# A selective-scan block: GpSimd takes two, four and two products with C in the three tiles of a step instead of four in each

**Trace summary.** One profiled execution on the slowest core, in us unless ns is written; L12 is line 12 of the kernel. 1 busy time (PEld: TensorE's weight loads), 2 busy tenths in 40 slices (PEclk: granted clock), 3 DMA queues, 4 the chain that ended last, 5 costly groups with the idle time before them and its releaser, 6 DMA issues.

```text
span 11237.5 us, 132464 instructions
## 1 busy us (share of the span) xinstructions
PE 8103.7 (72%) x25660; PEld 4277.1 (38%) x25660; DVE 9079.6 (81%) x7926; ACT 4890.9 (44%) x8334; POOL 8584.2 (76%) x4788
## 2 busy tenths in 40 slices
PE   5777777766677777776667777777666777777766
PEld 2333333344333333334433333333443333333344
DVE  6899999954689999995478999999547899998954
ACT  2444444442344444444234444444423444444442
POOL 3999999931399999993149999999313999999921
PEclk9899989986789989898678998899867899899986
DMA  3666666630266656653026655665302666666620
GB/s 93 181 185 184 186 188 186 184 82 5 81 184 185 183 178 189 187 182 78 6 86 182 187 181 174 190 186 182 79 5 84 184 187 183 187 189 181 185 59 9
DMA packets 701605, 1637.38 MB, mean 146 GB/s; under 512 B 188807, under 2 KB 204488, under 8 KB 700308
## 3 DMA queue, kind: packets, MB, share of 16 engines
q1 hardware_dynamic: 654068, 1594.44, 47.2%
q10 hardware_dynamic: 47104, 38.55, 1.2%
HBM read 1590.90 MB, written 41.75 MB: 145 GB/s over the span
## 4 chain that ended last, share of the span: by engine, by line
POOL 30%; issue 26%; PE 21%; DVE 13%; DMA 5%; SPq 2%; ACT 1%; POOLq 1%; DVEq 1%; ACTq 0%
POOL arena L491 14%; POOL arena L500 7%; PE ps L1195 6%; DMA arena<-bc_scratch 4%; DVE arena L887 4%; PE ps L1291 4%; DVE arena L898 3%; PE ps L1168 3%; POOL arena L484 2%; POOL arena L481 2%; SPq L390 2%; DVE xconv L872 2%; PE ps L1320 2%; POOL arena L479 2%; POOL arena L471 2%
## 5 line engine op out<-in xcount | busy, mean ns | idle before, releaser
L887 DVE TENSOR_TENSOR_SCAN arena<-ps,carry,arena 128x784 f32<-128x784 f32 x3072 | 5604.3, 1840 | 303.8 <-POOL arena L491 264.2
L491 POOL TENSOR_TENSOR arena<-arena 128x784 f32<-128x784 f32 x3072 | 5635.4, 1864 | 115.3 <-DMA arena<-bc_scratch 113.1
L1195 PE MATMUL ps<-arena,ident 128*128 128x392 f32 x12288 | 4997.0, 544 | 0.0
L637 ACT ACTIVATE ps<-arena,negA 128x784 f32<-128x784 f32 x3072 | 2814.3, 916 | 4154.1 <-DVE arena L887 3927.8
L1195 PEld LDWEIGHTS ps<-arena,ident 128*128 128x128 f32 x12288 | 2565.0, 213 | 1540.6 <-issue 511.2
L1187 PE MATMUL ps<-arena,sel 96*128 (+1 forms) x4608 | 1280.1, 363 | 2008.1 <-DVE arena L898 1729.3
L898 DVE TENSOR_TENSOR arena<-arena,ps 128x784 f32<-128x784 f32 x2304 | 2184.3, 948 | 389.2 <-PE ps L1187 388.3
L457 POOL TENSOR_TENSOR arena<-arena,neg_half 112x4 f32<-112x4 f32 (+1 forms) x176 | 204.9, 1180 | 1890.1 <-DVE arena L1001 1705.8
L1187 PEld LDWEIGHTS ps<-arena,sel 96*128 96x128 bf16 x4608 | 357.8, 101 | 3256.9 <-DVE arena L898 2554.2
L500 POOL TENSOR_TENSOR arena<-arena 128x784 f32<-128x784 f32 x768 | 1430.4, 1862 | 106.9 <-PE ps L1195 105.5
L479 POOL TENSOR_TENSOR arena<-arena 128x784 f32<-128x784 f32 x192 | 357.2, 1861 | 519.4 <-ACT arena L593 519.4
(11 more groups left out here) (141 smaller groups left out, 6262.4 us busy)
## 6 DMA issues: line engine op xcount, KB each, us to landing
arena<-bc_scratch SPq DMA_DIRECT2D x2560, 392.0 KB
arena<-bc_scratch SPq DMA_DIRECT2D x2560, 196.0 KB
bc_scratch<-arena ACTq DMA_DIRECT2D x64, 196.0 KB, 3.7
xconv<-in_x SPq DMA_DIRECT2D x8, 1176.0 KB, 13.3
xn_scratch<-arena SPq DMA_DIRECT2D x4, 2352.0 KB, 10.6
c_scratch<-arena ACTq DMA_DIRECT2D x64, 147.0 KB, 3.9
arena<-c_scratch ACTq DMA_DIRECT2D x64, 147.0 KB, 3.1
arena<-xn_scratch SPq DMA_DIRECT2D x4, 2352.0 KB, 13.4
```

What stands on the lines that cost most here:

```text
L491: pool.tensor_tensor(hb[:, (t * N + i) % HSLOTS, :], u[:, t, :], b_sb[:, j, :], ALU.mult).then_inc(dbx_ready, 1)
L637: act.activation(dA[i % 2], dt[:, t, :], ACT.Exp, scale=negA[:, k * UPS + t * N + i:k * UPS + t * N + i + 1]).then_inc(dA_ready, 1)
L887: dve.tensor_tensor_scan(here, dA[i % 2], here, carry[:, t * N + i:t * N + i + 1], ALU.mult, ALU.add).then_inc(h_ready, 1)
L1195: mm = pe.matmul(ps[:, y_bank + h, 0:RCH], ident[:], buf[:, h * RCH:(h + 1) * RCH], start=False, stop=False, skip_group_check=True)
```

**Timings so far.**

| | before |
|---|---|
| time, median of 3 | 11213.32 us (11207.93 to 11217.64) |
| the profiled execution's own time | 11239.32 us |
| its span in the profile | 11237.5 us |
| granted TensorE clock, mean | 0.857 |
| busy: TensorE / VectorE / ScalarE / GpSimd | 72% / 81% / 44% / 76% |
| scans on VectorE (L887) | 3072 |
| products with B on GpSimd (L491) | 3072 |
| products with C: VectorE (L898) / GpSimd (L500) | 2304 / 768 |

**Task.**

```python
# K_ = 4 directions, D_ = 192 channels, N_ = 16 states, L = 3136 positions, 8 images
def step(h, inp):
    xt, dtt, Bt, Ct = inp
    h = h * jnp.exp(dtt[..., None] * A) + (dtt * xt)[..., None] * Bt[:, :, None, :]
    return (h, jnp.einsum('bkdn,bkn->bkd', h, Ct))
_, ys = jax.lax.scan(step, h0, inps)
```

**Modification.** The positions that GpSimd multiplies with C, the same (1, 2, 9, 10) in each tile before, are now given for each tile: units 1 and 2 in tiles 0 and 2, units 1, 2, 9 and 10 in tile 1. The counters that were in products per tile are in products per step, the matrix that selects rows of C has 40 columns of blocks instead of 36, and SyncE issues the rows of the three tiles from code of their own instead of a loop over two and one for the last.

```diff
-POOLED = (1, 2, 9, 10)
-POOL_AT = (5, 7, 14, 15)
-ROW_AT = (2, 4, 10, 12)
-TOTAL_AT = (6, 11, 14, 15)
+POOLED = ((1, 2), (1, 2, 9, 10), (1, 2))
+POOL_AT = ((5, 7), (5, 7, 14, 15), (5, 7))
+ROW_AT = ((2, 4), (2, 4, 10, 12), (2, 4))
+TOTAL_AT = ((6, 11), (6, 11, 14, 15), (6, 11))
...
-DIRECT = tuple(i for i in range(N) if i not in POOLED)
-NP, ND = len(POOLED), len(DIRECT)
+DIRECT = tuple(tuple(i for i in range(N) if i not in own) for own in POOLED)
+NP, ND = sum(len(own) for own in POOLED), sum(len(own) for own in DIRECT)
+P_BEFORE = tuple(sum(len(own) for own in POOLED[:t]) for t in range(TILES))
+D_BEFORE = tuple(sum(len(own) for own in DIRECT[:t]) for t in range(TILES))
...
-        sel = sb("sel", [96, TILES * ND, 128], BF16)
+        sel = sb("sel", [96, ND, 128], BF16)
...
-                    with sp.Fori(0, TILES - 1) as t:
-                        tile(step, c % 2, t, False)
-                    with sp.Fori(TILES - 1, TILES) as t:
-                        tile(step, c % 2, t, True)
+                    for t in range(TILES):
+                        with sp.Fori(0, 1):
+                            tile(step, c % 2, t)
...
-                            if i in POOL_AT:
-                                times_c(g, t, POOL_AT.index(i))
+                            if i in POOL_AT[t]:
+                                times_c(step, g, t, POOL_AT[t].index(i))
...
-                    if i in POOLED:
+                    if i in POOLED[t]:
                         return
...
-                        for at, i in enumerate(DIRECT):
-                            pe.wait_ge(prod_ready, g * ND + (at + 1))
+                        for at, i in enumerate(DIRECT[t]):
+                            pe.wait_ge(prod_ready, step * ND + (D_BEFORE[t] + at + 1))
```

More of the change, by code:

```diff
@@ L357, in build @@
         st_sel = st_b2 + C
-        st_end = st_sel + TILES * ND * 128
+        st_end = st_sel + ND * 128
         assert st_end <= ARENA
@@ L362, in build @@
         staged_b2 = arena[0:TOK, st_b2:st_sel]
-        staged_sel = arena[0:REP, st_sel:st_end].rearrange("p (u c) -> p u c", u=UPS)
+        staged_sel = arena[0:REP, st_sel:st_end].rearrange("p (u c) -> p u c", u=ND)
         loads = [
@@ L382, in load_tokens, with spread_row @@
                                  tok_in[:, ds(p * 2 * BLK + s * BLK, BLK), :]).then_inc(x_loaded[s], 16)
-            def spread_row(dst, rows, t, last, i, done):
-                if not last:
+            def spread_row(dst, rows, t, i, done):
+                if t < 2:
                     sp.dma_start(dst, rows[t, i:i + 1, :].to_broadcast([128, T])).then_inc(done, 32)
@@ L392, in spread_rows, with tile @@
             def spread_rows(p):
-                def tile(step, par, t, last):
-                    g = step * TILES + t
+                def tile(step, par, t):
                     for i in range(N):
-                        sp.wait_ge(dbx_ready, g * N + (i + 1))
+                        sp.wait_ge(dbx_ready, step * UPS + (t * N + i + 1))
                         apart(sp)
[L399 to L402, removed]
+                        spread_row(b_sb[:, i % BSLOTS, :], bc_dram[par, 0], t, i, b_spread[i % BSLOTS])
+                        if i in ROW_AT[t]:
+                            at = ROW_AT[t].index(i)
+                            sp.wait_ge(pprod_ready, step * NP + (P_BEFORE[t] + at + 1))
                             apart(sp)
-                            spread_row(c_sb[:, at % CSLOTS, :], bc_dram[par, 1], t, last, POOLED[at],
+                            spread_row(c_sb[:, at % CSLOTS, :], bc_dram[par, 1], t, POOLED[t][at],
                                        c_spread[at % CSLOTS])
@@ L492, in direct, with times_c @@
                                        ALU.mult).then_inc(dbx_ready, 1)
-                def times_c(g, t, at):
-                    i, j = POOLED[at], at % CSLOTS
-                    pool.wait_ge(c_spread[j], g * 64 + (at // CSLOTS + 1) * 32)
+                def times_c(step, g, t, at):
+                    i, j, m = POOLED[t][at], at % CSLOTS, P_BEFORE[t] + at
+                    pool.wait_ge(c_spread[j], step * (NP // CSLOTS * 32) + (m // CSLOTS + 1) * 32)
                     pool.wait_ge(h_ready, g * N + (i + 1 + AHEAD))
-                    pool.wait_ge(pprod_used, g * NP + (at + 1))
+                    pool.wait_ge(pprod_used, step * NP + (m + 1))
                     pool.tensor_tensor(pprod[:, j, :], hb[:, (t * N + i) % HSLOTS, :], c_sb[:, j, :],
@@ L888, in scan, with times_c, add_y @@
                                            ALU.mult, ALU.add).then_inc(h_ready, 1)
-                def times_c(g, t, i):
-                    if i in POOLED:
+                def times_c(step, t, i):
+                    if i in POOLED[t]:
                         return
-                    at = DIRECT.index(i)
+                    g, at = step * TILES + t, DIRECT[t].index(i)
+                    m = step * ND + (D_BEFORE[t] + at)
                     dve.wait_ge(h_ready, g * N + (i + 1 + AHEAD))
-                    dve.wait_ge(c_ready, g * ND + (at + 1))
-                    dve.wait_ge(prod_used, g * ND + (at + 1))
+                    dve.wait_ge(c_ready, m + 1)
+                    dve.wait_ge(prod_used, m + 1)
                     dve.tensor_tensor(halves(prod[:, at % 2, :]), halves(hb[:, (t * N + i) % HSLOTS, :]), two(c_bank),
                                       ALU.mult).then_inc(prod_ready, 1)
-                def add_y(k, c, t, g):
-                    dve.wait_ge(prod_used, g * ND + (ND + 2))
-                    dve.wait_ge(pprod_used, g * NP + (NP + CSLOTS))
+                def add_y(k, c, t, step):
+                    dve.wait_ge(prod_used, step * ND + (D_BEFORE[t] + len(DIRECT[t]) + 2))
+                    dve.wait_ge(pprod_used, step * NP + (P_BEFORE[t] + len(POOLED[t]) + CSLOTS))
                     apart(dve)
@@ L929, in step_body @@
                             if i < N:
-                                times_c(g, t, i)
+                                times_c(step, t, i)
                             elif after is not None:
-                                times_c(g + 1, after, 0)
+                                times_c(step if after else step + 1, after, 0)
                             if i == 1 and t > 0:
-                                add_y(k, c, t - 1, g - 1)
+                                add_y(k, c, t - 1, step)
                             if nxt and t == 2 and i in (4, 9):
                                 split_dve_part((4, 9).index(i), step + 1)
-                    add_y(k, c, TILES - 1, g)
+                    add_y(k, c, TILES - 1, step)
                 for part in range(2):
@@ L944, in _ @@
                     scan(p * STEPS * TILES, 0, i)
-                times_c(p * STEPS * TILES, 0, 0)
+                times_c(p * STEPS, 0, 0)
                 for k in range(K):
@@ L1186, in spread @@
                     for h in range(2):
-                        mm = pe.matmul(ps[:, c_bank + h, 0:RCH], sel[:, t * ND + at, :],
+                        mm = pe.matmul(ps[:, c_bank + h, 0:RCH], sel[:, D_BEFORE[t] + at, :],
                                        slot(bc, par, slice(h * RCH, (h + 1) * RCH)), start=True, stop=True)
@@ L1197, in add, with total, pooled_totals @@
                     mm.then_inc(used, 1)
[L1199 to L1207, removed]
+                def total(step, t, at):
+                    add(prod[:, at % 2, :], prod_used, prod_ready, step * ND + (D_BEFORE[t] + at + 1))
+                def pooled_totals(step, t, i):
+                    for of, after in enumerate(TOTAL_AT[t]):
+                        if after == i:
+                            add(pprod[:, of % CSLOTS, :], pprod_used, pprod_ready,
+                                step * NP + (P_BEFORE[t] + of + 1 + CSLOTS))
                 def cleared(g):
@@ L1230, in step_body @@
                                 cleared(g)
-                                total(g, at)
+                                total(step, t, at)
                                 if piece:
@@ L1240, in step_body @@
                             else:
-                                if at + 1 < ND:
+                                if at + 1 < len(DIRECT[t]):
                                     spread(t, at + 1, par)
@@ L1247, in step_body @@
                                     spread(0, 0, next_par)
-                                total(g, at)
-                                pooled_totals(g, i)
+                                total(step, t, at)
+                                pooled_totals(step, t, i)
                 xproj(0, 0)
@@ L1436, in laid_out @@
     o["w_xp"], o["w_dt"] = xp, dtw
[L1437 to L1443, removed]
+    sel = zeros(REP, ND, 128)
+    for t in range(TILES):
+        for at, n in enumerate(DIRECT[t]):
+            for r in range(3):
+                for img in ((t,) if t < 2 else (0, 1)):
+                    cols = slice(None) if t < 2 else slice(64 * img, 64 * img + 64)
```

(1 more changed line is left out.)

**Outcome.** Change in run time: -1.5%.

| | before | after |
|---|---|---|
| time, median | 11215.48 us (11207.93 to 11226.77) | 11062.85 us (11011.26 to 11077.03) |
| ratio to before, 95% interval | | 0.9847 (0.9828 to 0.9866) |
| span of the profiled execution | 11237.5 us | 11048.9 us |
| granted TensorE clock, mean | 0.857 | 0.89 |

The ratio says 1.5% faster, between 150 and 193 us by its interval; the two medians lie 153 us apart, near the lower end. The after times spread over 66 us, where those of before spread over 19.

The account below looks back on a forecast made before the run. GpSimd bounds the scan stage before, VectorE after: 124.3 us busy plus waits of 2.05, 2.3 and 0.3 gives 129.0 us a step, 4.0 less, 256 us over 64 steps: 10,955 us, range 10,870 to 11,080 us.

Parts of the forecast that it names:

- the main cause: Scan stage: GpSimd, busy 130.5 of 133.0 us a step, bounds it; four products moved to VectorE take 7.5 us off GpSimd.
- 120.5 + 3.8 = 124.3 us busy: VectorE in a scan-stage step: its old busy time plus four moved products of 0.95 us each, making VectorE the bound.
- 4.0 us of a step taken off VectorE's wait for TensorE's spreads of C: Scan stage: of VectorE's 6.05 us wait a step, 4.0 us go, as pooled units 9 and 10 leave tiles 0 and 2.
- The 2.3 us of other waits of a step: VectorE's scan-stage waits other than for GpSimd's products with B and TensorE's spreads of C, kept at 2.3 us a step.
- 3.8 us of a step for the four added products: VectorE in the scan stage: four products more per step at 0.95 us each, added in full to its busy time.
- TensorE's four added spreads fit in its gaps: TensorE in the scan stage: four more spreads per step should cost no time, since it waits for VectorE after the change.
- The way to the other side: Scan stage: VectorE's idle time is not shortened, a step becomes 136.8 us, about 11,456 us in all; slower had chance 0.06.

**Why the prediction was right, and which step of it failed.**

It forecast 10,955 us, 256 us faster; the kernel took 11,063 us, a gain of 153 us. The direction and the main cause were right. One thing was missing from the sum, and three smaller terms were off and came out nearly even.

**Main cause: GpSimd bounded the scan stage, and four of its products in each step went to VectorE.** This is shown from two sides. With GpSimd's four products per tile kept and only their positions changed (9 and 11 instead of 9 and 10 in tiles 0 and 2), the kernel gained 0.26%, though VectorE's waits for TensorE fell by 151 us and TensorE's granted clock rose from 0.857 to 0.873. With the products moved, the scans' wait for GpSimd fell from 264.2 to 8.4 us, and the time by 1.5%. What was not separated is how much the broken-up pair at 9 and 10 gives once GpSimd is relieved: no run relieved GpSimd and kept the pair.

**The step that failed: VectorE's busy time was taken as the old one plus the moved products ("120.5 + 3.8 = 124.3 us busy").** It held that nothing else of VectorE's work would change its length. Its two small subtractions of a step, which have both inputs in SBUF, did: 152.4 us before, 269.5 us after, 117 us more, while one of them alone needs 0.35 us. Nearly every one waits until GpSimd's current instruction is over, and in six of 128 cases it was passed over by eight or nine instructions of GpSimd in a row, at 16 to 18 us each. In the kernel before about two thirds of such delays were hidden, since VectorE had 12 us of slack in a step: moving one input of the subtractions to PSUM took 107 us off them and 38 us off the time. After the change GpSimd no longer hides them: the same edit gained 230 us and brought it to 10,833 us. Without the extra 117 us the gain would have been 153 + 117 = 270 us; reckoned from the other end, 10,833 us plus the old surplus of 107 us is 10,940 us, 291 us under the 11,231 us of the kernel before. Both are estimates, and both are a little over the 256 us forecast, so the missing growth of the subtractions is more than the whole miss.

**A term of the wrong size: 4.0 us of a step taken off VectorE's wait for TensorE's spreads of C.** It measured 2.5 us (388.3 to 229.3 us over 64 steps). The wait was read as coming once in each tile and of equal length. It is of two kinds. In tiles 0 and 2 it follows the two pooled products side by side, with TensorE just out of 4.28 us of idle time and its granted clock at 0.51, the lower level of 1.2 GHz, for the eight adding matmuls behind it (5.42 us; elsewhere 2.80 us at 1.00, the level of 2.4 GHz). Those two places fell from 154 to 6 us over the run. In tile 1 it follows the projection of the next step, and is much longer:

```profile
1092.36 5.33 DVE L887 TENSOR_TENSOR_SCAN arena<-ps,carry,arena 128x784 f32<-128x784 f32 x3
1092.61 8.86 PE L1169 MATMUL ps<-xconv,w_xp 128*76 x12 [0.56 <-DVE arena L899]
1101.29 1.50 PE L1196 MATMUL ps<-arena,ident 128*128 128x392 f32 x4
1102.62 0.50 PE L1188 MATMUL ps<-arena,sel 96*128 x2
1103.16 0.97 DVE L899 TENSOR_TENSOR arena<-arena,ps 128x784 f32<-128x784 f32 x1 [5.46 <-PE ps L1188]
```

Twelve matmuls, 8.86 us together, stand between two spreads, and VectorE idles 5.46 us behind its three scans. The kernel before has the same wait in the same place:

```profile
1096.44 0.97 DVE L898 TENSOR_TENSOR arena<-arena,ps 128x784 f32<-128x784 f32 x1 [5.47 <-PE ps L1187]
```

Added up over the traces, this place holds 200 us of the 388 before, and 200 us of the 229 after.

**A term left at its old value that shrank.** The 2.3 us of other waits of a step were kept. The idle time ahead of VectorE's additions to y (107 us over the run before) is 8 us after. That is 1.5 us of a step, and it makes up for the mis-sized term.

**A price a little too high: 3.8 us of a step for the four added products.** Their durations do sum to that: 256 products more at 948 ns are 243 us, and their group grew by 242 us (2184.3 to 2426.2). But durations overlap: back to back, VectorE starts the next instruction 0.86 us after a product's start (at 1008.98 and 1009.84 us in one place of the trace). Between the two kernels with one input of the subtractions in PSUM, VectorE's busy time in the scan stage rose from 120.2 to 123.1 us of a step, 2.9 us.

**That TensorE's four added spreads fit in its gaps** was right: behind unit 8 of tiles 0 and 2, where VectorE now takes every product, TensorE does a spread and four adds in 2.0 us and then, in most places, waits 0.45 to 0.80 us for the next product.

**The way to the other side** (VectorE's idle time not shortened at all, 11,456 us) did not come: its idle time in the scan stage fell from 11.9 to 4.5 us of a step.

**What to carry to other kernels.**

When work moves from GpSimd to VectorE so that VectorE becomes the bound, look for VectorE instructions with both tensor inputs in SBUF, however small: their length is set by what GpSimd does, and time that was slack before is paid in full afterwards. Compare an instruction's shortest, median and longest duration: here a wide spread at a fixed shape was a collision, and one input moved to PSUM ended it. A wait summed over a run should be split by its places before a share of it is counted as saved.

**What the runs showed of the hardware.**

A VectorE subtraction of 128 x 196 with two SBUF inputs takes 0.34 us alone, ends some 0.22 us after GpSimd's current instruction when it meets one, and delays GpSimd's next by about 0.12 us. It is not sure of its turn at the end of that instruction: with GpSimd's instructions overlapping by some 0.05 us it was passed over by up to nine of them, 18.06 us at worst. In all nine long cases of the two kernels it got in only when GpSimd itself paused, for 2.06 us after the change and 10.3 to 10.5 us before it. With one input in PSUM it took 0.34 to 0.37 us in all 128 cases. What decides whether it gets its turn at the first chance or not was not tried. That it happens in some steps and not in others goes with the spread of the changed kernel's times: 66 us over four executions with two SBUF inputs, 8 us with one.
